# A fused attention and FFN layer on eight cores: constants behind the weights, and two units projected ahead of the loop

### What is the reference?

```python
# attention, per sequence of 2048 tokens, D = 1024, 16 heads of 64
qkv = x @ qkv_w + qkv_b
q, k, v = jnp.split(qkv, 3, axis=-1)
local = _local_attention(heads(q), heads(k), heads(v))     # window of 128 keys
pooled = x.reshape(B, nlat, chunk, D).mean(axis=2)         # 64 latents of 32 tokens
rq = x @ rq_w + rq_b                                       # 4 latent heads of 64
rk, rv = jnp.split(pooled @ rkv_w + rkv_b, 2, axis=-1)
lat_out = softmax(rq rk^T * lscale + mask) rv
remote = lat_out @ rout_w + rout_b
gate = jax.nn.sigmoid(local @ gl_w + remote_h @ gr_w)
attn = (gate * local + (1.0 - gate) * remote_h) @ out_w + out_b
# FFN with ternary weights and 8-bit activations, INNER = 4096
def _weight_quant(w):
    scale = 1.0 / jnp.clip(jnp.mean(jnp.abs(w)), 1e-05)
    wq = jnp.clip(jnp.round(w * scale), -1.0, 1.0) / scale
...
x = _layernorm(x + attn)
x = _layernorm(x + ffn(x))
```

### What was edited?

SyncE loads only the identity ahead of the weights; the mask, the biases and the constants that are needed late come behind nine blocks or behind all of them. ScalarE loads the bias columns. GpSimd does five memsets (of vT only the column of ones' place). The turns -2 and -1 are replaced by start functions, which project unit 0 and unit 1 (all but rq of unit 1) block by block as the weights come; turn 0 projects no q, k or v of a next unit. The first pass takes one chunk in each of steps 0 to 7 and two in steps 8 to 51; the means are formed at step 54, and the second pass takes 16 chunks in 17 steps from step 56 (before: 8 in 9 from step 52).

```diff
-P2_0 = 52
+MEAN_S = 54
+P2_0 = 56
...
+START = ([("x", g, 0) for g in range(2)] + [("q", i, 0) for i in range(4)] +
+         [("x", g, 1) for g in range(2)] + [("q", i, 1) for i in range(4)] + [("rq", 0, 0)] +
+         [("k", i, u) for u in range(2) for i in range(4)] +
+         [("v", i, u) for u in range(2) for i in range(4)])
...
 def p2_chunks(s):
...
-    lo = 8 * (s - P2_0) // 9 if s >= P2_0 else 0
-    hi = 8 * (s - P2_0 + 1) // 9 if s >= P2_0 else 0
+    lo = 16 * (s - P2_0) // 17 if s >= P2_0 else 0
+    hi = 16 * (s - P2_0 + 1) // 17 if s >= P2_0 else 0
...
+def p1_chunks(s):
+
+    if 0 <= s < 8:
+        return range(s, s + 1)
+    return range(min(2 * s - 8, NCH), min(2 * s - 6, NCH)) if s >= 8 else range(0)
...
     def sync_attention(e):
-        for nm in ("ident", "identf32", "ones32", "newer", "latmask", "valid"):
+        e.dma_start(out=A("ident"), in_=cin["ident"]).then_inc(sm["c_id"], 16)
+        for n in range(9):
+            s_stage(e, n)
+        for nm in ("newer", "valid", "latmask"):
             e.dma_start(out=A(nm), in_=cin[nm]).then_inc(sm["c_in"], 16)
-        for nm in ("bcols", "bv", "bo", "brv"):
+        for nm in ("bv", "brv"):
             e.dma_start(out=A(nm), in_=hv[nm]).then_inc(sm["c_in"], 16)
-        for n in range(len(STAGED)):
+        for n in range(9, len(STAGED)):
             s_stage(e, n)
+        for nm in ("identf32", "ones32"):
+            e.dma_start(out=A(nm), in_=cin[nm]).then_inc(sm["c_end"], 16)
+        e.dma_start(out=A("bo"), in_=hv["bo"]).then_inc(sm["c_end"], 16)
         for n in range(4):
             s_chunk(e, n)
...
+    def tensor_start(e):
+        e.wait_ge(sm["c_id"], 16)
+        for u in range(2):
+            for g in range(2):
+                t_x(e, u, g)
+            for i in range(4):
+                t_qk(e, "q", u, i)
+        t_rq(e, 0)
+        for u in range(2):
+            for i in range(4):
+                t_qk(e, "k", u, i)
+        for u in range(2):
+            for i in range(4):
+                t_v(e, u, i)
+        e.wait_ge(sm["c_in"], 5 * 16)
+
     def tensor_attention(e):
-        e.wait_ge(sm["c_in"], 10 * 16)
-        e.wait_ge(sm["v_setup"], 1)
-        for v in range(-2, NU + 2):
-            now, new, old = 0 <= v < NU, 0 <= v + 1 < NU, 0 <= v - 1 < NU
+        tensor_start(e)
+        for v in range(NU + 2):
+            now, new, old = 0 <= v < NU, 2 <= v + 1 < NU, 0 <= v - 1 < NU
...
     def v_setup(e):
-        e.wait_ge(sm["c_in"], 10 * 16)
         e.memset(A("cols")[:, 0:1], 1e-5)
...
-        e.memset(A("poolT"), 0.0)
-        e.memset(A("rkbd"), 0.0)
-        e.memset(A("rvbd"), 0.0)
-        e.memset(A("vT"), 2.0)
-        e.memset(A("acc"), 0.0)
+        e.wait_ge(sm["c_b"], 16)
...
+    def vector_start(e):
+        v_setup(e)
+        for n in range(6):
+            v_cast(e, n)
+        v_rq(e, 0)
+        v_cast(e, 6)
+        v_k(e, 0, 0)
+        v_cast(e, 7)
+        v_k(e, 0, 1)
+        v_cast(e, 8)
+        v_k(e, 0, 2)
+        v_k(e, 0, 3)
+        e.wait_ge(sm["g_setup"], 1)
+        v_pool(e, 0)
+        for i in range(4):
+            v_cast(e, 9 + i)
+            v_k(e, 1, i)
+        e.wait_ge(sm["c_in"], 5 * 16)
+        v_v(e, 0, 0)
+        v_cast(e, 13)
+        v_v(e, 0, 1)
+        v_cast(e, 14)
+        v_v(e, 0, 2)
+        v_v(e, 0, 3)
+        for i in range(4):
+            v_v(e, 1, i)
...
-                if 0 <= s < NCH // 2 and s % 2 == 0:
-                    v_p1(e, 2 * s)
+                for k in p1_chunks(s):
+                    if k % 4 == 0:
+                        v_p1(e, k)
...
+    def scalar_start(e):
+        e.dma_start(out=A("bcols"), in_=hv["bcols"]).then_inc(sm["c_b"], 16)
+        table(e, EXPTANH_ID)
+        for u in range(2):
+            for g in range(2):
+                a_x(e, u, g)
+            e.wait_ge(sm["v_setup"], 1)
+            for i in range(4):
+                a_q(e, u, i)
...
+    def g_setup(e):
+        e.memset(A("poolT"), 0.0)
+        e.memset(A("rkbd"), 0.0)
+        e.memset(A("rvbd"), 0.0)
+        e.memset(A("vT").rearrange("p (n c) -> p n c", c=65)[:, :, 64:65], 2.0)
+        e.memset(A("acc"), 0.0)
+        e.drain().then_inc(sm["g_setup"], 1)
+
     def gpsimd_attention(e):
         g_xb(e, 0)
+        g_setup(e)
         g_xb(e, 1)
         e.wait_ge(sm["v_cast"], 11)
```

More of the change, by code:

```diff
@@ L57, with fill_order @@
         [("o", 0, -1), ("o", 1, -1), ("lt", 0, 0)]]
-FLAT = [f for fs in FILL for f in fs]
-NF = len(FLAT)
+START = ([("x", g, 0) for g in range(2)] + [("q", i, 0) for i in range(4)] +
+         [("x", g, 1) for g in range(2)] + [("q", i, 1) for i in range(4)] + [("rq", 0, 0)] +
+         [("k", i, u) for u in range(2) for i in range(4)] +
+         [("v", i, u) for u in range(2) for i in range(4)])
+def fill_order():
+    out = list(START)
+    for v in range(NU + 2):
+        for step in FILL:
+            out += [(kind, part, v + du) for kind, part, du in step
+                    if 0 <= v + du < NU and (kind, part, v + du) not in START]
+    return out
+FILLS = fill_order()
+FILL_AT = {f: n for n, f in enumerate(FILLS)}
 LEAVES = {"x": ("a_x", 2), "q": ("a_q", 4), "k": ("v_k", 4), "v": ("v_v", 4), "rq": ("v_rq", 1),
@@ L63 @@
           "r": ("v_r", 4), "lt": ("a_lt", 2), "g": ("a_th", 4), "o": ("v_y1", 4)}
[L66 to L69, removed]
 def fill_bank(kind, part, u):
-    return 4 + fill_number(kind, part, u) % 4
+    return 4 + FILL_AT[kind, part, u] % 4
 def fill_before(kind, part, u):
[L78 to L86, removed]
+    n = FILL_AT[kind, part, u] - 4
+    if n < 0:
+        return None
+    k, p, w = FILLS[n]
+    nm, per = LEAVES[k]
+    return nm, per * w + p + 1
 def p2_chunks(s):
-    lo = 8 * (s - P2_0) // 9 if s >= P2_0 else 0
-    hi = 8 * (s - P2_0 + 1) // 9 if s >= P2_0 else 0
+    lo = 16 * (s - P2_0) // 17 if s >= P2_0 else 0
+    hi = 16 * (s - P2_0 + 1) // 17 if s >= P2_0 else 0
     return range(min(lo, NGU), min(hi, NGU))
+def p1_chunks(s):
+    if 0 <= s < 8:
+        return range(s, s + 1)
+    return range(min(2 * s - 8, NCH), min(2 * s - 6, NCH)) if s >= 8 else range(0)
 def build_consts():
@@ L182 @@
 SEM_NAMES = (
-    "c_in stg0 stg1 stg2 stg3 v_cast w_rout w_o w_gl w_gr xb_ld res_ld0 res_ld1 y1_st0 y1_st1 "
+    "c_id c_b c_in c_end g_setup stg0 stg1 stg2 stg3 v_cast w_rout w_o w_gl w_gr xb_ld res_ld0 res_ld1 y1_st0 y1_st1 "
     "v_setup ch0 ch1 ch2 ch3 v_p1 a_p1 t_mean v_mean g_p2 a_p2 tw0 tw1 tw2 tw3 "
@@ L334, in sync_attention @@
                 s = 8 * v + j
[L335 to L338, removed]
+                if s < P2_0:
+                    for k in p1_chunks(s):
+                        s_chunk(e, k + 4)
+                        n += 1
                 else:
@@ L641, in t_mean @@
         e.wait_ge(sm["a_p1"], NCH // 4 * 3)
-        e.wait_ge(sm["v_nrm"], NCH // 2 + 2 - 3)
+        e.wait_ge(sm["v_nrm"], MEAN_S - 3)
+        e.wait_ge(sm["c_end"], 3 * 16)
         e.matmul(pf(3, 0, NCH), A("ones32"), A("acc"), start=True, stop=True).then_inc(
@@ L658, in tensor_attention @@
                     t_trans(e, s - 2)
-                if s == NCH // 2 + 2:
+                if s == MEAN_S:
                     t_mean(e)
@@ L690, in tensor_attention @@
                         t_ls(e, v)
+                    if v + 1 < NU:
+                        t_rq(e, v + 1)
                     if new:
-                        t_rq(e, v + 1)
                         t_qk(e, "k", v + 1, 1)
@@ L1046, in v_mean @@
         e.drain().then_inc(sm["v_mean"], 1)
-    def vector_attention(e):
[L1049 to L1053, removed]
+    def vector_start(e):
[24 more added lines that the diff above has]
+            v_v(e, 1, i)
+    def vector_attention(e):
+        vector_start(e)
+        for v in range(NU + 2):
+            now, new, old = 0 <= v < NU, 2 <= v + 1 < NU, 0 <= v - 1 < NU
             last = 0 <= v - 2 < NU
@@ L1063, in vector_attention @@
                 if j == 0:
-                    if now:
+                    if now and v >= 1:
                         v_pool(e, v)
@@ L1081, in vector_attention @@
                         v_lsub(e, v)
+                    if v + 1 < NU:
+                        v_rq(e, v + 1)
                     if new:
-                        v_rq(e, v + 1)
                         v_k(e, v + 1, 1)
@@ L1094, in vector_attention @@
                 if j == 5:
-                    if v == -1:
-                        for n in range(9, len(STAGED)):
-                            v_cast(e, n)
                     if old:
@@ L1434, in a_tape @@
                         sm["tw%d" % (k % 4)], 16)
+    def scalar_start(e):
[7 more added lines that the diff above has]
+                a_q(e, u, i)
     def scalar_attention(e):
[L1437 to L1440, removed]
+        scalar_start(e)
+        for v in range(NU + 1):
+            now, new, old = 0 <= v < NU, 2 <= v + 1 < NU, 0 <= v - 1 < NU
             for j in range(8):
@@ L1468, in scalar_attention @@
```

(6 more changed lines are left out.)

### What did one profiled run look like?

The page is one execution under the profiler, slowest core; times in us unless marked ns, Lnnn a source line. Parts: engine busy times, 40 slices in busy tenths (PEclk is TensorE's granted clock), DMA queues, the critical chain, the costliest instruction groups (busy, mean ns, idle before and its releaser), DMA issues.

```text
span 2390.2 us, 42409 instructions; the slowest of 8 cores (2370.2 to 2390.2 us)
## 1 busy us (share of the span) xinstructions
PE 2146.8 (90%) x13474; PEld 1144.7 (48%) x13474; DVE 1682.4 (70%) x2862; ACT 764.1 (32%) x1474; POOL 452.9 (19%) x576
## 2 busy tenths in 40 slices
PE   4789888989999863698999999999999999999997
PEld 3455665655666531343444444444444444444442
DVE  3788787888777873576885875876857858728672
ACT  1466665666656550253210211201201202201100
POOL 0133333545545541231000000000000000000000
PEclk9899999999999986799999999999999999999997
DMA  9877776445554434684242332332333332313312
GB/s 273 214 197 217 212 199 182 114 132 152 147 166 134 126 106 155 214 249 174 89 177 98 140 136 95 133 141 98 143 130 124 129 118 88 124 71 113 117 67 92
DMA packets 91686, 345.77 MB, mean 145 GB/s; under 512 B 10704, under 2 KB 23376, under 8 KB 77136
## 3 DMA queue, kind: packets, MB, share of 16 engines
q1 hardware_dynamic: 58896, 269.05, 34.5%
q10 hardware_dynamic: 27648, 62.93, 7.3%
q0 software_dynamic: 4928, 11.08, 3.3%
HBM read 291.18 MB, written 62.91 MB: 148 GB/s over the span
## 4 chain that ended last, share of the span: by engine, by line
PE 71%; DVE 9%; DVEq 6%; issue 5%; DMA 4%; ACT 2%; POOL 1%; SPq 1%; ACTq 0%; POOLq 0%
PE ps L753 31%; PE ps L802 19%; PE ps L459 6%; PE ps L634 5%; PE ps L470 2%; DMA slab<-tff 2%; DVEq L995 2%; DVE pm L1232 2%; DVE d L993 1%; DVEq L871 1%; PE ps L609 1%; PE ps L481 1%; PE ps L536 1%; PE ps L519 1%; PE ps L554 1%
## 5 line engine op out<-in xcount | busy, mean ns | idle before, releaser
L753 PE MATMUL ps<-xqT,ring 128*128 128x512 bf16 x4096 | 897.3, 381 | 14.4 <-DVE inner L1206 9.1
L753 PEld LDWEIGHTS ps<-xqT,ring 128*128 128x128 fp8e4 x4096 | 399.7, 98 | 498.2 <-issue 28.7
L1520 ACT ACTIVATE sg<-ps,mcols 128x512 f32<-128x512 f32 x256 | 175.9, 687 | 1015.6 <-PE ps L753 938.1
L802 PE MATMUL ps<-ring,q 128*128 128x512 fp8e4 x2048 | 458.3, 387 | 1.6 <-ACT xqT L1483 1.6
L802 PEld LDWEIGHTS ps<-ring,q 128*128 128x128 bf16 x2048 | 202.9, 99 | 251.2 <-issue 46.2
L1206 DVE TENSOR_TENSOR inner<-sg,ps 128x512 f32<-128x512 f32 x256 | 174.9, 684 | 186.5 <-PE ps L753 168.0
L1232 DVE TENSOR_REDUCE pm<-inner 128x512 f32<-128x2048 f32 x56 | 206.4, 3686 | 2.6 <-DVE inner L1206 2.4
L1369 ACT ACTIVATE P<-ps,nmax 128x128 bf16<-128x128 f32 x512 | 146.5, 376 | 167.0 <-DVE nmax L872 166.2
L1178 DVE TENSOR_TENSOR qt<-inner,sxbc 128x512 f32<-128x512 f32 x256 | 175.0, 684 | 4.6 <-issue 0.5
L1191 DVE TENSOR_SCALAR q<-qt 128x512 bf16<-128x512 f32 x256 | 107.4, 420 | 89.1 <-PE ps L802 89.0
L1635 POOL TENSOR_TENSOR ors<-omv,cols 128x1 f32<-128x1 f32 x32 | 12.8, 401 | 803.7 <-DVE omv L1290 803.7
(11 more groups left out here) (153 smaller groups left out, 2517.5 us busy)
## 6 DMA issues: line engine op xcount, KB each, us to landing
ring<-tape SPq DMA_DIRECT2D x96, 1024.0 KB, 4.8
slab<-tff SPq DMA_DIRECT2D x160, 512.0 KB, 5.7
res<-xin SPq DMA_DIRECT2D x32, 512.0 KB, 5.6
y1d<-res SPq DMA_DIRECT2D x32, 512.0 KB, 6.0
ys<-y1d SPq DMA_DIRECT2D x32, 512.0 KB, 8.8
y1nd<-ys ACTq DMA_DIRECT2D x32, 512.0 KB, 2.9
dslab<-tff ACTq DMA_DIRECT2D x32, 512.0 KB, 7.1
yb<-y1nd SPq DMA_DIRECT2D x32, 512.0 KB, 8.2
```

The lines of the kernel that those rows point to most:

```text
L753: mm = e.matmul(pf(bs + og % 4), seg[:, ((og % 8) * 8 + k) * 128:((og % 8) * 8 + k + 1) * 128], A("xqT")[:, (i % 2) * 4096 + k * 512:(i % ...
L802: mm = e.matmul(pf(bk + t), A("q2")[:, kk * 512 + t * 128:kk * 512 + (t + 1) * 128], seg[:, (kk % 16) * 512:(kk % 16 + 1) * 512], start=(k ...
L1520: e.activation(A("sg")[:, (c % 2) * 512:(c % 2 + 1) * 512], pf(bank_s(i) + (2 * c) % 4), AF.Silu, scale=A("mcols")[:, 0:1]).then_inc(sm["a ...
```

### How fast was the old version?

| | before |
|---|---|
| time, median of 3 | 2378.91 us (2377.54 to 2379.0) |
| profiled execution, slowest core | 2390.2 us |
| cores, profiled execution | 2370.2 to 2390.2 us |
| PE busy | 2146.8 us (90%) |
| DVE busy | 1682.4 us (70%) |
| ACT busy | 764.1 us (32%) |
| POOL busy | 452.9 us (19%) |
| DMA | 345.77 MB, mean 145 GB/s |

### Did it help?

The kernel needs nearly the same time, 0.46% more.

The changed kernel takes 2390.59 us (median of 4, 2386.6 to 2392.04) against 2378.95 us before (2377.54 to 2380.87). The ratio is 1.0046, with a 95% interval of 1.0033 to 1.0059: about 11 us slower. The profiled execution after is the quickest of its four (2386.6 us; its slowest core spans 2385.0 us), and the profiled one before was longer than any of those timed (2390.2 us), so the two spans don't show the difference; the stages do.

What follows compares the result with a forecast made beforehand. The prediction took weight loading, then the loop's first waits, to bound the kernel's beginning. Start 5 and turn 12 make 17 us, less 2 and 0.5: about 14.5 us below 2378.9, so 2364 us, range 2356 to 2373.

Steps and rivals of the forecast that it cites:

- The loop starts 3 to 7 us sooner: Beginning of the kernel: sooner weight loads and unit 1's projections ahead of the loop start it 3 to 7 us sooner.
- filling for idle time: Ahead of the loop: most of unit 1's 21 us of q, k and v fits into TensorE's idle time.
- what pushes the first step back: Ahead of the loop: v waits for the last weights and delays the first score step; 32 matmuls took 9.27 us there.
- Unit 0's turn takes 37 us in place of 48.8: Unit 0's loop turn: loses about 14 us of projections and half its 16 slab chunks, taking 37 us, not 48.8.
- The postponed sums give back 2 us: Unit 6: the eight postponed chunks return in four steps at 0.5 us a step, costing 2 us.
- the denser second pass at most 1: Second pass over the weights: its denser schedule costs perhaps nothing to 1 us.
- The other units and the FFN keep their times: Remaining units and the FFN: no change in time.
- the way in which it would fail: Start: late chunks and casts queued with sums awaiting TensorE stall loads; unit 1 no sooner, 2381 us; slower by over 0.2%: 0.03.

### Why was the prediction wrong?

The forecast was 2364 us; the kernel took 2390.59 us, against 2378.95 before. The forecast was a sum: the loop starts 5 us sooner, unit 0's turn is 12 us shorter, and 2.5 us are given back later, 14.5 us less in all. Counted the same way up to unit 15, the first term came out as 7.3 us later, the second as 2.7 us shorter, and 3.8 us were given back: 8.4 us more.

**The loop starts 3 to 7 us sooner. This step failed, and it is the main cause of the slower time.** The first step began 7.3 us later (85.3 against 78.0 us, median of cores). The forecast counted TensorE's work for unit 1 as filling for idle time, and didn't follow the order in which the queues meet. TensorE's program has x and q of unit 1 ahead of rq and k of unit 0. There is one tile for x, so x of unit 1 was requested only after unit 0's had been transposed, and landed at 38.2 us. VectorE's program has the cast of the seventh weight block behind rq of unit 0. So VectorE waited 23.0 us, no block was cast between 28.58 and 53.38 us, the four staging buffers stayed full, and from 44 to 56 us the DMA share was 0.13 where it had been 0.99. The lead of 8 us that the sooner loads had at the sixth block (28.58 against 36.79 us) became a lag of 12 us at the seventh (53.38 against 41.67). Everything behind it in the stream moved too: the first slab (a chunk of the FFN weights) was issued 6 us later than before, in the median of the cores. The Trainium skill (TensorE: Matmul & The Clock Gate, Part 1, "Architectural detail") says that VectorE's queue is strictly first in, first out; this trace agrees, with an idle VectorE for 22.96 us in front of rq although landed blocks stood behind it.

**What shows it.** With nothing changed but the order of TensorE's start (rq and k of unit 0 ahead of x and q of unit 1), the wait of VectorE fell from 23.0 to 2.2 us, the pause of the DMA went, the first step began at 78.8 and unit 1 at 121.2 in place of 133.2 us, and the kernel ran at 0.9979 (0.9959 to 0.9999, from three executions) of the time before. With nothing changed but VectorE's order (seven casts ahead of rq), the pause went too, and unit 1 began at 127.0 us; the first step stayed at 87.0 us, as TensorE then waited 5.72 us for VectorE's rq. With nothing changed but the second x tile, loaded at once, the first step began at 78.2 us and unit 1 at 126.3 us, at 1.0011 (1.0001 to 1.0021) of the time before. Three ways to cut the same chain at three places each bring unit 1 forward by 6 to 12 us. The last two together gave 126.5 us and no more, because seven casts ahead of rq make TensorE wait 10.49 us for VectorE.

**Why the loop starts no sooner even without that chain.** With rq and k of unit 0 ahead the first step began at 78.8 us, against 78.0 before the change, so the forecast gain of 3 to 7 us is missing there too. The loads did gain: the last weight block was cast at 67.11 us in place of 73.34. But TensorE made v of both units in front of the first scores, 13.76 us of work from 62.22 us on, where v of one unit had taken 9.27 us from 62.36 us on. The forecast had named v as what pushes the first step back and counted too little for it: v needs the last large weights, so the idle time that TensorE had earlier is of no use to it. No kernel with v of unit 1 behind the first scores was run.

**The halves of the change.** The rebuilt start alone made the kernel slower by 1.0031 (1.0019 to 1.0043), with unit 1 7.8 us late and unit 15 just as late. The new schedule of the weight sums alone gave 0.9990 (0.9978 to 1.0003). So the loss is the start's. On top of the rebuilt start the schedule saved 3.2 us in unit 0's turn and cost 3.8 us behind unit 1, so it didn't pay for the start.

**Unit 0's turn takes 37 us in place of 48.8.** The direction was right, the size was not. From the first step to unit 1 it took 47.9 us against 50.6 before. The forecast counted TensorE's work that leaves the turn as time that leaves it. TensorE's busy time in the turn did fall, from 36.11 to 19.26 us, but the turn had other limits. First, the forecast let the slab come in time, and VectorE waited 7.4 to 10.0 us for it, depending on the core; with the casts first, where it waits at most 2.4 us, this turn took 40.0 us. The slab landed 18 us later than before, 6 us of it by the later issue and 12 us because the transfer took 27.4 us in place of 15.8. With the own x tile it was issued at 59.7 us, sooner than the 60.8 us of before, and still took 28.2 us. So its lateness is not the start's chain alone; three constants of 640 KB that now stand ahead of it in SyncE's queue are a possible reason that no run tests. (The slab transfer that held the chain for 33.16 us before was issued at 62.72 us, 16 us ahead of the turn, so only half of it lay in the turn.) Second, the steps that are left form a chain of scores, maximum and exponential that no fills shorten, with the three-part bias of the output projection in it (VectorE works on it from 99.87 to 107.3 us). The granted clock of TensorE in the turn fell from 0.81 to 0.61, but that needn't have cost time: 16 matmuls of rq took 2.61 us in this turn, and 3.60 us in the same turn before the change. How the 3 us between 40.0 and 37 divide was not tried.

**The postponed sums give back 2 us, the denser second pass at most 1.** Measured 3.8 us between unit 1 and unit 15 in the changed kernel and 3.3 us with the schedule alone, nearly all in turns 6 to 8; with the start alone it is 0.0. Turn 6, in which the postponed sums fall, is 2.0 us longer in the changed kernel (56.6 against 54.6 us), as forecast; turns 7 and 8, with the denser second pass, are 1.8 us longer together, where at most 1 was forecast.

**The other units and the FFN keep their times.** Right: 719.5 us from unit 1 to unit 15 before and with the start alone, and 1394 to 1397 us of FFN in every kernel.

**The warning.** The forecast did name the way in which it would fail, casts in one queue with work that waits for TensorE, but priced it as "unit 1 no sooner", 2381 us, and gave slower a chance of 3 in 100. The diff and the trace before had what it needed: the landing of an x tile beside the weights (15.5 us there, for unit 1's), the one x tile, the order of START, and the seventh cast behind rq.

**What stays open.** The traces explain 8.4 us up to unit 15, of which 4.6 belong to the beginning; the timed difference is 11 us with an interval from 8. That the two agree at its lower end is all that can be said. And no kernel here reached the forecast: the best was 5 us under the time before. Its first step was still at 78.8 us, and on three of its eight cores VectorE still waited 5.2 to 8.1 us for the slab. Why the first slab's transfer takes 27 to 33 us in five of the six kernels with the new start, and 15.8 us in the one before (medians of the cores), is open too.

### What carries over to other kernels?

When work is moved into a gap, follow the programs of all engines step by step from the first one that waits, not busy time against idle time: 12 us of staging were lost because a cast stood behind a result that stood behind a tile that shared its buffer with another. A producer of buffers (here the casts that free the staging area) should not stand, in its engine's queue, behind anything that waits for a slower chain, and what that chain needs first should stand first: one order of TensorE was worth 12 us at the beginning of unit 1's turn. But casts put ahead of everything turn the wait round, so each queue has to be ordered by when its inputs come. And work taken out of a stretch shortens it only as far as its engine was the limit there: 17 us less of TensorE's work made unit 0's turn 3 us shorter.

### What did the runs show of the hardware?

- A transfer of one x tile on GpSimd's queue, 1 MB read and 512 KB written, took 17.81 us and then 16.30 us from issue to landing beside weight blocks of 1 MB on SyncE's queue, the first of which was cast at 8.88 us. The Trainium skill (DMA: Bandwidth & Descriptors, "Issuing engines are not separate DMA queues") says that transfers of all issuing engines run on the same 16 DMA engines and interleave; the trace agrees, with a DMA share of 0.99 from 22 to 44 us. In the kernel before, where it was issued 5.6 us ahead of the first weight block, the first of these transfers took 8.7 us. Loaded into a tile of its own and issued at 2.48 us, x of unit 1 took 25.5 us to land, at 28.0 us, which is still 10 us sooner than the 38.2 us that it had when it waited for the tile of unit 0.
- With TensorE's fills for unit 1's q, k and v taken out, the turn of unit 0, which waits for other engines, ran at a lower granted clock: 0.61, 0.59 and 0.57 in three such kernels, 0.81 before. These are means between the two levels, 1.2 and 2.4 GHz, over the whole turn, and they don't tell at which level a given matmul ran: 16 matmuls of rq took 2.61 us in this turn after and 3.60 us in it before, against 1.91 us ahead of the loop. The projections ahead of the loop ran at 1.00 from 22 to 80 us in the kernel with unit 0 first, where they follow each other closely; before, they had 0.92 and 0.72 in the stretches from 22 to 44 and from 44 to 56 us.
